# Local attention: the choice of heads as four masked output projections, with product copies, biases and the rounded rows on ScalarE

## The edit

Four weights wo are made once, each the output weight with the rows of all but one head of a half set to zero. ScalarE copies the whole product of a unit (four heads, 128 x 512) from PSUM to SBUF, and TensorE adds up four projections, one for each head, in place of one after VectorE's choice. ScalarE also adds the biases of queries, keys and values, and writes the rounded rows NTh (after the last two query copies of the step); VectorE's remainder NTl still waits for them.

```diff
--- before.py
+++ after.py
@@ -207,13 +207,8 @@
 
     def high(self, act, t, bank):
         act.wait_ge(self.transposed, t + 3)
-        self.nc.scalar.activation(self.sh.NTh[:, :, t * P:(t + 1) * P], bank.rearrange("p (c n) -> p c n", c=EC),
+        self.nc.scalar.activation(self.sh.NTh[:, :, bass.ds(t * P, P)], bank.rearrange("p (c n) -> p c n", c=EC),
                                   ACT.Copy).then_inc(self.high_done, 1)
-
-    def high_by_vector(self, vec, t, bank):
-        vec.wait_ge(self.transposed, t + 3)
-        self.nc.vector.tensor_copy(self.sh.NTh[:, :, bass.ds(t * P, P)], bank.rearrange("p (c n) -> p c n", c=EC)
-                                   ).then_inc(self.high_done, 1)
 
     def low(self, vec, t, bank):
         vec.wait_ge(self.high_done, t + 1)
@@ -288,7 +283,8 @@
         mx, su, rc = (sb("wa_" + x, [P, 4, 16]) for x in ("mx", "su", "rc"))
         pt = sb("wa_pt", [P, 2, 2, 2, P])
         vt = sb("wa_vt", [P, 2, 2, P])
-        oh = sb("wa_oh", [P, 2, UNIT_T])
+        oh = sb("wa_oh", [P, 2, HH, UNIT_T])
+        wo = sb("wa_wo", [P, HH, P])
 
         SC = sh.PS[:, 0:2, 0:256]
         OH = sh.PS[:, 2:6, 0:2 * HH * BLK]
@@ -299,9 +295,9 @@
 
         LOADS = ((0, FIRST), (FIRST, TT))
         x_loaded, ctx_loaded = ([part for a, b in LOADS for part in [sem(f"wa_{x}{a}")] * (b - a)] for x in ("x", "ctx"))
-        names = ("const_loaded loaded zeroed padded ct_tr ct_hi ct_lo w_tr w_ready stats aggr veps std rstd normed "
+        names = ("const_loaded loaded zeroed padded ct_tr ct_hi ct_lo w_tr w_ready wo_ready stats aggr veps std rstd normed "
                  "q_mm k_mm v_mm q_biased q_ready k_ready v_ready sc_mm keyed banded maxed subbed exped summed recip probs "
-                 "rowed vt_mm vt_copied oh_mm selected oh_copied ao_mm x_added").split()
+                 "rowed vt_mm vt_copied oh_mm oh_copied ao_mm x_added").split()
         S = {x: sem("wa_" + x) for x in names}
 
         with nc.Block() as block:
@@ -424,7 +420,11 @@
                         pe.wait_ge(S["vt_copied"], m + 3 if live(m + 2, UNITS) else UNITS)
                         if not isinstance(n, int) or m >= 1:
                             pe.wait_ge(S["x_added"], m)
-                        nc.tensor.matmul(AO, wT[:, 3, :], oh[:, (u - 5) % 2, :], start=True, stop=True).then_inc(S["ao_mm"], 1)
+                        else:
+                            pe.wait_ge(S["wo_ready"], 1)
+                        for h in range(HH):
+                            last = nc.tensor.matmul(AO, wo[:, h, :], oh[:, (u - 5) % 2, h, :], start=h == 0, stop=h == HH - 1)
+                        last.then_inc(S["ao_mm"], 1)
 
                     m = n - 4
                     if live(m, UNITS):
@@ -459,6 +459,10 @@
                     half = slice(b2 * SEQ, (b2 + 1) * SEQ)
                     nc.vector.tensor_copy(wT[half, :, half], PJ[half, 0:4 * SEQ].rearrange("p (i c) -> p i c", i=4))
                 nc.vector.tensor_copy(bias[:], PJ[:, 4 * SEQ:4 * SEQ + 4]).then_inc(S["w_ready"], 1)
+                vec.wait_ge(S["w_ready"], 1)
+                for h in range(HH):
+                    last = nc.vector.tensor_scalar(wo[:, h, :], wT[:, 3, :], hh4[:, h:h + 1], None, ALU.mult)
+                last.then_inc(S["wo_ready"], 1)
 
                 def normalise(t, slot):
                     if not isinstance(t, int) or t >= 2:
@@ -467,13 +471,7 @@
                     nc.vector.tensor_scalar(xn[:, slot:slot + 1, :], sh.X[:, one, :], mv[:, one, 0], rstd[:, one],
                                             ALU.subtract, ALU.mult).then_inc(S["normed"], 1)
 
-                def add_bias(t, which, mm, dst, ready):
-                    vec.wait_ge(S[mm], t + 1)
-                    nc.vector.tensor_scalar(dst, PJ, bias[:, which:which + 1], None, ALU.add).then_inc(S[ready], 1)
-
                 normalise(0, 0)
-                vec.wait_ge(S["padded"], 4)
-                vec.wait_ge(S["w_ready"], 1)
 
                 def step(n, u, t):
                     q, slot = u % 4, u // 4
@@ -488,17 +486,6 @@
                         vec.wait_ge(S["banded"], m + 1)
                         nc.vector.reduce_max(mx[:, w, :], sm[:, w, :, :], AX_X).then_inc(S["maxed"], 1)
 
-                    if live(t + 1, TT):
-                        if q == 0:
-                            if not isinstance(t, int) or t >= 0:
-                                vec.wait_ge(S["q_ready"], t + 1)
-                            add_bias(t + 1, 0, "q_mm", qp[:], "q_biased")
-                        if q == 1:
-                            add_bias(t + 1, 1, "k_mm", kp[:, 1 - slot, PAD:PAD + E], "k_ready")
-                        if q == 2:
-                            if not isinstance(t, int) or t >= 1:
-                                vec.wait_ge(S["vt_mm"], 4 * t)
-                            add_bias(t + 1, 2, "v_mm", vp[:, 1 - slot, PAD:PAD + E], "v_ready")
                     if q == 3 and live(t + 2, TT) and (not isinstance(t, int) or t >= -1):
                         normalise(t + 2, slot)
 
@@ -508,7 +495,6 @@
                     if q == 2 and live(t - 2, TT - 1):
                         norm.normalise(vec, t - 2, slot)
                     if q == 3 and live(t - 2, TT - 1):
-                        norm.high_by_vector(vec, t - 2, PJ)
                         norm.low(vec, t - 2, PJ)
 
                     m, w = n - 2, (u - 2) % 4
@@ -543,20 +529,6 @@
                         nc.vector.scalar_tensor_tensor(x, AO.rearrange("p (a e) -> p a e", a=1), bias[:, 3:4], x,
                                                        ALU.add, ALU.add).then_inc(S["x_added"], 1)
 
-                    m = n - 4
-                    if live(m, UNITS):
-                        vec.wait_ge(S["oh_mm"], m + 1)
-                        if not isinstance(n, int) or m >= 2:
-                            vec.wait_ge(S["ao_mm"], m - 1)
-                        own = oh[:, u % 2, :].rearrange("p (i x) -> p i x", i=4)
-                        for h in range(HH):
-                            part = OH[:, :, h * 2 * BLK:(h + 1) * 2 * BLK]
-                            if h == 0:
-                                nc.vector.tensor_scalar(own, part, hh4[:, h:h + 1], None, ALU.mult).then_inc(S["selected"], 1)
-                            else:
-                                vec.wait_ge(S["selected"], (HH - 1) * m + h)
-                                nc.vector.scalar_tensor_tensor(own, part, hh4[:, h:h + 1], own, ALU.mult,
-                                                               ALU.add).then_inc(S["selected" if h < HH - 1 else "oh_copied"], 1)
                     if isinstance(n, int) and c < TT:
                         vec.wait_ge(S["ct_hi"], c + 1)
                         tok = slice(c * P, (c + 1) * P)
@@ -606,8 +578,14 @@
                     act.wait_ge(S["veps"], k)
                     nc.scalar.activation(std[:, some], veps[:, some], ACT.Sqrt).then_inc(S["std"], 1)
 
+                def add_bias(t, which, mm, dst, ready):
+                    act.wait_ge(S[mm], t + 1)
+                    nc.scalar.activation(dst, PJ, ACT.Identity, bias=bias[:, which:which + 1]).then_inc(S[ready], 1)
+
                 deviations(1, range(FIRST))
                 act.wait_ge(S["const_loaded"], 16)
+                act.wait_ge(S["padded"], 4)
+                act.wait_ge(S["w_ready"], 1)
 
                 def step(n, u, t):
                     q, slot = u % 4, u // 4
@@ -630,16 +608,35 @@
                     if q == 1 and live(t - 2, TT - 1):
                         norm.root(act, t - 2, slot)
 
+                    if live(t + 1, TT):
+                        if q == 0:
+                            add_bias(t + 1, 0, "q_mm", qp[:], "q_biased")
+                        if q == 1:
+                            if not isinstance(t, int) or t >= 1:
+                                act.wait_ge(S["sc_mm"], 4 * t)
+                            add_bias(t + 1, 1, "k_mm", kp[:, 1 - slot, PAD:PAD + E], "k_ready")
+                        if q == 2:
+                            if not isinstance(t, int) or t >= 1:
+                                act.wait_ge(S["vt_mm"], 4 * t)
+                            add_bias(t + 1, 2, "v_mm", vp[:, 1 - slot, PAD:PAD + E], "v_ready")
                     if q >= 1 and live(t + 1, TT):
                         if q == 1:
                             act.wait_ge(S["q_biased"], t + 2)
-                            if not isinstance(t, int) or t >= 1:
-                                act.wait_ge(S["sc_mm"], 4 * t)
                         for h in range(3 * q - 3, min(3 * q, WH)):
                             last = nc.scalar.activation(qx[:, 1 - slot, :, h, :], qp[:].rearrange("p (k t) -> p k t", t=BLK),
                                                         ACT.Copy, scale=hm[:, h:h + 1])
                         if q == 3:
                             last.then_inc(S["q_ready"], 1)
+                    if q == 3 and live(t - 2, TT - 1):
```

(9 more changed lines are left out.)

## The computation

```python
def _L0_xattn_ref(x, cond, Wq, bq, Wk, bk, Wv, bv, Wo, bo):
    HEADS = 8
    WINDOW = 16
    def _pointwise(W, b, t):
        return jnp.einsum('oc,bct->bot', W, t) + b[None, :, None]
    B, C, T = x.shape            # 16, 64, 512
    ...
    q = _pointwise(Wq, bq, x)
    k = _pointwise(Wk, bk, cond)
    v = _pointwise(Wv, bv, cond)
    k = jnp.pad(k, ((0, 0), (0, 0), (pad_left, pad_right)))
    v = jnp.pad(v, ((0, 0), (0, 0), (pad_left, pad_right)))
    idx = jnp.arange(T)[:, None] + jnp.arange(W)[None, :]
    ...
    dots = jnp.einsum('bhdt,bhdtw->bhtw', qh, k_win) * scale
    attn = jax.nn.softmax(dots, axis=-1)
    out = jnp.einsum('bhtw,bhdtw->bhdt', attn, v_win)
    out = out.reshape(B, C, T)
    return _pointwise(Wo, bo, out)
...
x = x + _L0_xattn_ref(_layernorm(x, axis=-1), ctx_4096, ...)
x = x + _L0_ffn_ref(_layernorm(x, axis=-1), ...)
x = x + _L1_xattn_ref(_layernorm(x, axis=-1), ctx_4096, ctx_4096, ...)
x = x + _L1_ffn_ref(_layernorm(x, axis=-1), ...)
return x
```

## The kernel as it stood

| | |
|---|---|
| median of three runs | 1229.55 us |
| lowest, highest | 1228.13, 1231.02 us |
| the profiled execution: its span | 1225.3 us |
| PE (matmul) busy | 1136.3 us (93%) |
| PEld (weight load) busy | 916.8 us (75%) |
| DVE busy | 728.4 us (59%) |
| ACT busy | 343.0 us (28%) |
| POOL busy | 487.3 us (40%) |

### Profiler output for the unedited kernel

How to read it: one execution, slowest core, us unless ns; L and a number is a source line. 1 busy time by engine, 2 the same in 40 slices (tenths; PEclk the granted TensorE clock), 3 DMA queues, 4 the chain that set the end, 5 groups by cost and what they waited for, 6 DMA issues and landing times. The chain is left out here.

```text
span 1225.3 us, 23905 instructions
## 1 busy us (share of the span) xinstructions
PE 1136.3 (93%) x9182; PEld 916.8 (75%) x9182; DVE 728.4 (59%) x1526; ACT 343.0 (28%) x800; POOL 487.3 (40%) x518
## 2 busy tenths in 40 slices
PE   6686776999999889999999999999999998999998
PEld 3343444788888688888888888888888875788887
DVE  5799999454444675665655656656566566522222
ACT  3545542322222332222222222222222224110100
POOL 0665564152213345445454454544544420221310
PEclk9768665899999989999999999999999998999999
DMA  6000000321111021101011010110111000121111
GB/s 203 2 3 1 0 3 2 79 86 52 46 31 37 18 79 34 45 27 53 26 33 48 26 52 27 44 35 27 50 28 27 10 1 18 39 65 35 51 34 68
DMA packets 40988, 47.36 MB, mean 39 GB/s; under 512 B 8968, under 2 KB 22408, under 8 KB 40904
## 3 DMA queue, kind: packets, MB, share of 16 engines
q1 hardware_dynamic: 40488, 45.09, 12.5%
q0 software_dynamic: 416, 1.05, 0.3%
HBM read 44.03 MB, written 2.10 MB: 38 GB/s over the span
## 5 line engine op out<-in xcount | busy, mean ns | idle before, releaser
L102 PE MATMUL PS<-NTl,ca_wqh 128*128 128x256 f32 x512 | 144.4, 282 | 0.0
L101 PE MATMUL PS<-NTh,ca_wqh 128*128 128x256 f32 x512 | 144.3, 282 | 0.0
L103 PE MATMUL PS<-NTh,ca_wql 128*128 128x256 f32 x512 | 144.3, 282 | 0.0
L1339 DVE TENSOR_REDUCE ca_su<-room 128x4 f32<-128x256 f32 x64 | 26.8, 419 | 155.3 <-ACT room L1267 155.3
L1619 DVE SCALAR_TENSOR_TENSOR X<-PS,rf_we,X 128x512 f32<-128x512 f32 x64 | 47.8, 750 | 118.9 <-PE PS L103 118.9
L1368 DVE TENSOR_TENSOR room<-PS,ca_sinT 64x512 f32<-64x512 f32 (+1 forms) x192 | 115.1, 599 | 2.6
L101 PE MATMUL PS<-ca_woh,ca_aTh 128*128 128x512 f32 x256 | 108.2, 423 | 3.2 <-DVE X L1356 3.1
L103 PE MATMUL PS<-ca_woh,ca_aTl 128*128 128x512 f32 x256 | 103.3, 404 | 0.0
L102 PE MATMUL PS<-ca_wol,ca_aTh 128*128 128x512 f32 x256 | 102.5, 400 | 0.0
L103 PE MATMUL PS<-ca_wqh,NTl 128*128 128x512 f32 x256 | 100.9, 394 | 0.0
L102 PE MATMUL PS<-ca_wql,NTh 128*128 128x512 f32 x256 | 100.3, 392 | 0.0
(11 more groups left out here) (180 smaller groups left out, 2775.0 us busy)
## 6 DMA issues: line engine op xcount, KB each, us to landing
ca_raw<-in_L_Wq SPq DMA_DIRECT2D x32, 256.0 KB, 2.7
ca_raw<-in_L_Wo SPq DMA_DIRECT2D x32, 256.0 KB, 2.6
ca_raw<-in_experts SPq DMA_DIRECT2D x32, 256.0 KB, 2.6
room<-in_L_Wg SPq DMA_DIRECT2D x10, 256.0 KB, 2.7
room<-in_L_Wu SPq DMA_DIRECT2D x10, 256.0 KB, 3.0
room<-in_L_Wd SPq DMA_DIRECT2D x10, 256.0 KB, 3.7
ca_kvraw<-in_L_Wk SPq DMA_DIRECT2D x8, 256.0 KB, 3.4
ca_kvraw<-in_L_Wv SPq DMA_DIRECT2D x8, 256.0 KB, 3.7
```

Source lines behind the costliest of these rows:

```text
L101: nc.tensor.matmul(out, l_hi, r_hi, start=first, stop=False)
L102: nc.tensor.matmul(out, l_hi, r_lo, start=False, stop=False)
L103: return nc.tensor.matmul(out, l_lo, r_hi, start=False, stop=last)
L1339: nc.vector.reduce_sum(su[:, w, :], sm[:, w, :, :], AX_X).then_inc(S["summed"], 1)
```

## A guess before measuring

VectorE set the pace, but a circle through ScalarE's run to NTh would hold each tile to about 24.5 us. Terms +10, -4, +1 and +1 gave +8 us: 1237 us, range 1221 to 1250 us.

## Measured

The kernel now needs 0.52% more time.

The changed kernel takes 1235.61 us in the median of four runs (1234.45 to 1236.50), the kernel before 1229.76 us (four runs, 1228.13 to 1231.02). The ratio is 1.0052, with a 95% interval of 1.0038 to 1.0066: slower by half a per cent. The two profiled executions lie further apart, 1225.3 against 1233.9 us of span (8.6 us, against 5.9 us between the medians). The profiled execution of the kernel before is among its fastest: the spans of 32 further executions run from 1225.1 to 1230.5 us, while the four of the changed kernel lie between 1232.6 and 1234.7 us. So accounts of the two profiled executions add up to more than the medians show.

A forecast was written before the change was run, and what follows sets the result against it.

The forecast's parts named there:

- VectorE sets the pace: Where the change acts, VectorE was said to bound the kernel, busy 24.14 of 25 us before the change.
- some 8.5 us a tile: Work taken from VectorE per tile: four head selections a unit, three biases and the 512-element pass NTh.
- The circle of 24.5 us a tile by a ScalarE run of 14 us: ScalarE's run, exponential at q=1 to NTh at q=3, plus 10.5 us without ScalarE: a tile 2 us over before.
- The term of +10 us for five tiles: Five tiles having query copies and layer norm rows together were to lose 10 us in all.
- The first two tiles gain 4 us: The two first tiles lack layer norm rows and were to gain some 2 us each, -4 us.
- The start costs 1 us: Making the four weights ahead of the first normalisation was to cost 1 us.
- The end costs 1 us: The last tile was to lose 1 us.
- TensorE as a further push towards slower: TensorE, busy 17.93 of 25 us at clock 0.70, gets three more matmuls a unit; no size given.
- The other side, 1204 us: If NTh comes early enough that VectorE hardly waits, a unit needs 4.8 us; 32 units give about 1204 us.

## Afterwards

### Why the prediction was right, and where its steps missed

The forecast was 1237 us, slower, by a ScalarE that delivers NTh too late. The time is 1235.6 us, and the direction and its cause hold. That the number came so near is in part luck: several of the terms behind it were off and cancelled. Tiles and steps are measured below by the start times of GpSimd's scaling of the exponentials, which comes once a step; "the middle tile" is the first one behind unit 8.

**The main cause, shown.** The loss is made by moving the rounded rows NTh to ScalarE, behind the exponential and two query copies. In the step where a tile's NTh is written, VectorE takes the maximum, GpSimd the difference (1.28 us), ScalarE the exponential (0.63 us), two query copies (1.32 us) and NTh (0.58 us), and only then can VectorE make NTl. VectorE stands idle for 3.44 us in that step, and the step takes 8.70 us where it took 6.16 us before. With NTh alone put back on VectorE the step takes 5.99 us and the kernel 1223.0 us, 12.6 us less and 0.5% faster than before the change (0.9934 to 0.9967). With NTh left on ScalarE but put ahead of the two query copies the wait falls to 2.2 us, the tile gets 1.2 us shorter and the kernel takes 1231.8 us. So the copies make 1.2 us of the 2.7 us a tile that NTh costs; the other 1.5 us remain with only the exponential, which waits for GpSimd, ahead of it. NTh ahead of the exponential too was not tried.

**The parts, priced by the middle tile.** The tile went from 22.77 to 23.53 us. Moving the choice of heads alone gives 0.62 us (22.15 us with biases and NTh on VectorE), moving the biases as well gives 1.32 us (20.83 us), and moving NTh costs 2.70 us; together they make the 0.76 us. The order hardly matters: with the biases on VectorE and NTh on ScalarE the tile is 24.83 us, so the biases give 1.30 us and NTh costs 2.68 us that way round. Later tiles lose up to 0.99 us.

**VectorE sets the pace, and its work does not come back whole: right, for a second reason too.** The prediction took some 8.5 us a tile from VectorE, and held that ScalarE's row would keep part of the gain back; it does, at q=3. The second reason is one that it did not have. The choice of heads was 1.4 us a unit and gave only 0.10 to 0.18 us a step (5.67 to 5.57, 4.94 to 4.77, 6.16 to 5.98): it had stood in the time in which GpSimd adds the band (1.27 us), and now VectorE waits about 1.1 us there, ahead of every maximum.

**The circle of 24.5 us a tile by a ScalarE run of 14 us: wrong step.** The prediction took everything from the exponential at q=1 to NTh at q=3 as one unbroken run that closes the circle. In the changed kernel's profile the run has a gap of 0.48 us ahead of the exponential at q=3, which waits for GpSimd. With all biases put back on VectorE, so that this run is two passes shorter, the wait ahead of NTl stays at 3.42 us, the gap grows to 1.62 us, and the kernel takes 1239.5 us instead of 1235.6. The circle goes through every step by VectorE and GpSimd, and through ScalarE only within the step at q=3. The tile is 23.5 us and not 24.5, and it was 22.8 us before and not 22.5. The term of +10 us for five tiles came out as +6.0 us between units 8 and 25 of the profiled executions.

**The first two tiles gain 4 us: mis-sized.** They gained 2.5 us: against the kernel before, the changed kernel's profiled execution is 5.28 us late at the first unit and 2.75 us late at unit 8.

**The start costs 1 us: mis-sized.** The prediction counted the four weights alone, and they did cost 0.9 us. At the same clock from 14 to 20 us ScalarE's row of three biases, eight query copies and the rounded context copies costs another 1.5 us; in the profiled execution TensorE was besides granted 0.50 of its clock from 14 to 20 us, which cost 1.9 us more, and it reached the first weights 0.9 us later; the same code has neither loss in the execution with NTh on VectorE. With the first tile's biases put back on VectorE the first unit came 2.4 us sooner, counted from the first normalisation and at a slightly higher clock, but the time stayed within its uncertainty (1235.4 us). What the start is worth in the median is therefore open.

**The end costs 1 us: about right.** The lateness in the profiled executions grew from 8.6 us at the last unit to 10.2 us at the next sublayer's first matmul, and the four projections show there: with one in place of four this stretch is 3.5 us shorter.

**TensorE as a further push towards slower: not in the middle tile, a little elsewhere.** With three of the four projections left out every step of the middle tile has the same length within 0.01 us, and the kernel takes 1233.3 us, 2.3 us less. The profiles show 3.5 us less at the end and 0.5 us less in the one step in which the loop starts over. The prediction reckoned with a clock of 0.70 as before the change; the changed kernel was granted 0.93 from 125 to 150 us, and the one with a single projection 0.66. The higher clock comes with the added matmuls in every execution: the mean over the whole span is 0.955 to 0.969 in each one with four projections and 0.929 to 0.939 in each one with one, the kernel before among them. Four projections at the low clock are in no profile of a middle tile, so what they would cost there is open.

**The other side, 1204 us:** it needed NTh to come early enough. With NTh back on VectorE that condition is met, and the kernel takes 1223 us, so the price of that case was far too good. It had 4.8 us for every step, and the steps take 4.24, 4.78, 5.82 and 5.99 us (q=0 to 3), 20.8 us a tile instead of 19.2. It left out work that stays on VectorE: the normalisation for the second sublayer stands in the step at q=2, the normalisation of the next tile, NTh and NTl in the step at q=3. The start and the stop at the loop's turn told below come on top.

### What to carry to other kernels

A pass is moved to a lightly used engine at the price of that engine's program order: before moving it, write down what stands ahead of it in the same step and what that in turn waits for, and compare the end of this row with the moment at which the consumer now gets the data. Here one pass of 0.68 us, moved off the busiest engine, cost 2.7 us a tile, while the biases beside it, for whose results VectorE is not seen to wait, gained 1.3 us. Also look at what a pass is hiding before counting its removal as a gain: 1.4 us of selection a unit gave 0.10 to 0.18 us, as a wait for another engine lay under it. And look at the turn of a loop after adding instructions to its body: here it cost 2.7 us once, told below.

### What the runs showed of the hardware

**A VectorE pass that waits out GpSimd.** The normalisation for the second sublayer (128 x 512 f32, SBUF to SBUF) takes 0.64 us in the middle tiles before, and 1.30 us after, in all of its places there. The rows, first before, then changed, then changed with the biases on VectorE:

```profile
145.37 1.05 POOL L584 TENSOR_TENSOR wa_sm<-wa_sm,wa_mx 128x512 f32<-128x512 f32 x1 [0.97 <-DVE wa_mx L489]
...
146.05 0.64 DVE L197 TENSOR_SCALAR qT<-X,norm_mv,norm_rstd 128x512 f32 x1
```

```profile
102.98 1.05 POOL L556 TENSOR_TENSOR wa_sm<-wa_sm,wa_mx 128x512 f32<-128x512 f32 x1 [0.80 <-DVE wa_mx L487]
103.00 1.30 DVE L197 TENSOR_SCALAR qT<-X,norm_mv,norm_rstd 128x512 f32 x1
```

```profile
129.14 1.05 POOL L573 TENSOR_TENSOR wa_sm<-wa_sm,wa_mx 128x512 f32<-128x512 f32 x1 [0.80 <-DVE wa_mx L493]
...
129.82 0.64 DVE L197 TENSOR_SCALAR qT<-X,norm_mv,norm_rstd 128x512 f32 x1
```

In all three the pass ends 0.27 us after GpSimd's (146.69 and 146.42, 104.30 and 104.03, 130.46 and 130.19), wherever it began; the other way round, the difference that begins while VectorE normalises the next tile takes 1.28 us instead of 1.05. The bias ahead of it had moved the pass to the end of GpSimd's, so taking this bias of 0.74 us away gave nothing: the step at q=2 is 5.82 us without it and 5.83 us with it. The Trainium skill, page "SBUF — State Buffer", section "Who interferes with whom", says that a VectorE pass in a mode with two ports and a GpSimd instruction take a shared pair of ports as an exclusive lock, the later one waiting for the earlier to end. That the later one is held back the traces show in both directions, 1.30 us against 0.64 us and 1.28 us against 1.05 us. The recorded spans are shorter than a full wait would make them: the same kind of pass takes 0.54 us with GpSimd idle, and here it ends 0.27 us after GpSimd's recorded end. Whether this pass ran in a mode with two ports no trace shows.

**A stop of TensorE at the loop's turn, with four projections only.** The loop's body has eight steps and runs twice. In the step in which it starts over, TensorE's first matmul comes after 4.16 us of idle time in which it waited for nothing that the profile shows. First the row of the changed kernel, then of the one with NTh on VectorE, then of the one with a single projection:

```profile
115.66 1.71 PE L351 MATMUL PS<-wa_xn,wa_wT 128*128 128x512 f32 x2 [4.16 <-issue]
```

```profile
110.04 1.39 PE L356 MATMUL PS<-wa_xn,wa_wT 128*128 128x512 f32 x2 [3.88 <-issue]
```

```profile
113.44 2.07 PE L351 MATMUL PS<-wa_xn,wa_wT 128*128 128x512 f32 x2 [1.92 <-DVE NTl L216]
```

In the changed kernel NTl had ended at 113.01 us, 2.65 us before this matmul; in its other middle tiles the matmul starts 0.1 to 0.3 us after NTl. With three projections of each unit left out it starts 0.13 us after NTl here too (113.31 us), and 0.14 us in the kernel before. So the stop comes with the added matmuls; by what, their number in the loop's body or something else, is open. In the changed kernel the wait for NTh covers most of it: the step that bears it takes 5.37 us, 4.86 us with one projection, and its like 4.78 us. With NTh on VectorE TensorE is needed sooner and the step takes 7.50 instead of 4.78 us, and VectorE waits 2.5 us in it for the scores. So the four projections cost 2.7 us once in that kernel, hidden for the most part while NTh was late.
